# A small vision tower on one core: the left-out keys' attention in two parts, a product and its maximum in one operation, and more zero products

**Profile.** The page is one execution under the profiler, slowest core; times in us unless marked ns, Lnnn a source line. Parts: engine busy times, 40 slices in busy tenths (PEclk is TensorE's granted clock), DMA queues, the critical chain, the costliest instruction groups (busy, mean ns, idle before and its releaser), DMA issues.

```text
span 342.2 us, 6092 instructions
## 1 busy us (share of the span) xinstructions
PE 290.7 (85%) x2308; PEld 261.7 (76%) x2308; DVE 258.2 (75%) x711; ACT 208.5 (61%) x493; POOL 14.3 (4%) x39
## 2 busy tenths in 40 slices
PE   8999989889898999999978136299769889999991
PEld 7979568889898999999967024177546579999991
DVE  1355778889888888888676898987668679888851
ACT  1063575665676776868459397886032777777750
POOL 0530000000000000000010004100000000000000
PEclk9999999999999999999999555599987999999996
DMA  7990024505142240300000000004100035542401
GB/s 250 296 284 3 0 73 186 192 13 181 51 144 98 98 162 2 107 3 0 2 0 2 0 2 2 0 0 160 57 1 2 0 99 170 161 155 91 93 2 47
DMA packets 10572, 27.27 MB, mean 80 GB/s; under 512 B 1368, under 2 KB 2216, under 8 KB 10544
## 3 DMA queue, kind: packets, MB, share of 16 engines
q1 hardware_dynamic: 10096, 26.20, 23.6%
q0 software_dynamic: 448, 0.69, 0.7%
HBM read 26.44 MB, written 0.45 MB: 79 GB/s over the span
## 4 chain that ended last, share of the span: by engine, by line
PE 49%; DVE 28%; ACT 12%; issue 3%; DMA 3%; SPq 1%; DVEq 0%; ACTq 0%
PE bank L600 21%; PE bank L659 7%; PE bank L580 5%; ACT hid_hi L1037 4%; PE bank L644 3%; PE bank L642 3%; DMA score_area<-w_l_dram 3%; DVE hidden_area L1358 3%; DVE fc_lo L1339 2%; ACT fc_hi L1013 2%; DVE hid_lo L1363 2%; PE bank L873 2%; DVE pj_parts L1342 2%; ACT pj_parts L1015 1%; DVE bn L1259 1%
## 5 line engine op out<-in xcount | busy, mean ns | idle before, releaser
L1037 ACT ACTIVATE hid_hi<-hidden_area 128x260 fp32r<-128x260 f32 x144 | 55.6, 422 | 45.4 <-DVE hidden_area L1358 44.5
L600 PE MATMUL bank<-hid_hi,pj_parts 128*128 128x260 f32 x288 | 76.9, 288 | 4.8 <-DVE hid_lo L1363 4.8
L1363 DVE TENSOR_TENSOR hid_lo<-hidden_area,hid_hi 128x260 fp32r<-128x260 f32 x144 | 56.3, 427 | 10.2 <-ACT hid_hi L1037 0.8
L600 PEld LDWEIGHTS bank<-hid_hi,pj_parts 128*128 128x128 f32 x288 | 54.1, 188 | 6.7 <-DVE hid_lo L1363 6.0
L1030 ACT ACTIVATE hidden_area<-bank 128x260 f32<-128x260 f32 x144 | 48.4, 377 | 4.7 <-PE bank L644 4.1
L600 PE MATMUL bank<-xt_hi,fc_hi 128*128 128x260 f32 x144 | 41.6, 289 | 1.6 <-ACT hidden_area L1028 1.3
L644 PE MATMUL bank<-xt_lo,fc_lo 128*128 128x260 f32 x144 | 41.3, 287 | 0.0
L659 PE MATMUL bank<-hid_hi,pj_parts 128*128 128x260 f32 x144 | 40.7, 283 | 0.0
L600 PE MATMUL bank<-hid_lo,pj_parts 128*128 128x260 f32 x144 | 40.7, 282 | 0.0
L659 PE MATMUL bank<-hid_lo,pj_parts 128*128 128x260 f32 x144 | 40.7, 282 | 0.0
L600 PE MATMUL bank<-xt_lo,fc_hi 128*128 128x260 f32 x144 | 40.7, 282 | 0.0
(11 more groups left out here) (293 smaller groups left out, 544.8 us busy)
## 6 DMA issues: line engine op xcount, KB each, us to landing
raw_area<-fc_dram SPq DMA_DIRECT2D x8, 768.0 KB, 4.3
raw_area<-pj_dram SPq DMA_DIRECT2D x8, 576.0 KB, 5.4
xn<-comb_dram SPq DMA_DIRECT2D x12, 260.0 KB, 3.2
raw_area<-fc_dram SPq DMA_DIRECT2D x6, 512.0 KB, 4.1
embed_area<-embed_in_dram SPq DMA_DIRECT2D x8, 352.0 KB, 6.3
hidden_area<-comb_dram SPq DMA_DIRECT2D x9, 260.0 KB, 3.2
raw_area<-pj_dram SPq DMA_DIRECT2D x6, 384.0 KB, 4.4
score_area<-w_l_dram SPq DMA_DIRECT2D x1, 576.0 KB, 9.7
```

What stands on the lines that cost most here:

```text
L600: mm = pe.matmul(out, lhs[a], rhs[b], start=start and n == 0, stop=stop and n == 2, skip_group_check=True)
L1037: act.activation(hid_hi[:, x % 3, tok], hid_w[:, x % 2, tok], ACT.Copy).then_inc(hid_hi_ready[y], 1)
L1363: dve.tensor_tensor(hid_lo[:, x % 3, tok], hid_w[:, x % 2, tok], hid_hi[:, x % 3, tok].bitcast(F32), ALU.subtract).then_inc(hid_lo_ready[y ...
```

**Starting point.**

| what | value |
|---|---|
| time, median of 3 runs | 344.35 us (344.24 to 344.67) |
| the profiled execution, its own time | 344.05 us |
| its span in the trace | 342.2 us |
| PE busy | 290.7 us (85%) |
| DVE busy | 258.2 us (75%) |
| ACT busy | 208.5 us (61%) |
| mean granted TensorE clock | 0.932 |

**Task.**

```python
# first attention, per image, S = 65 tokens
attn = jnp.einsum('bqd,bkd->bqk', q, k) * 0.1
attn = attn * attn + attn
attn_out = jnp.einsum('bqk,bkd->bqd', attn, v)
out = jnp.einsum('bsd,ed->bse', attn_out, Wo) * 0.1
...
# second attention: 12 heads of 16
attn, kv_scale = fq_act(attn)             # needs the minimum and maximum of the whole tensor
attn = int_softmax(attn, kv_scale)        # polynomial times a power of two, over its sum
out = jnp.einsum('bhnm,bhmd->bhnd', attn, v)
out = out.transpose(0, 2, 1, 3).reshape(B, N, C)
out, _ = fq_act(out)                      # minimum and maximum again
out = jnp.einsum('bnc,oc->bno', out, fq_weight(w_proj)) + b_proj
out, _ = fq_act(out)                      # y: minimum and maximum again
```

**Modification.** The weights and the left-out exponentials of the last product of `times_v` become float32r, in two parts that lie in one tile of 102 rows: ScalarE's rounded copy in rows 0 to 37, and what the rounding left (`e_last_lo`, a subtraction on VectorE) in rows 64 to 101. `v_last` holds the values twice to match. So the product is one of float32r instead of one of float32. ScalarE copies the 38 rows in one operation instead of two of 6 rows; two small zero products set the rows between beforehand. In `output`, the product by the reciprocal sums and the maximum become one operation. Three times two zero products are added in the first attention (2 and 1 ahead of the groups of each half), and 5 and 4 around y's statistics.

```diff
-LR = 38
+LR = 102
...
-        e_last = hidden_area.take(LR, [4, 128])
+        e_last = hid_lo_words[0:LR, 256:768].rearrange("p (i q) -> p i q", i=4)
...
-        v_last = sb("v_last", [LR, 4, NH, 2, HD + 1])
+        v_last = sb("v_last", [LR, 4, NH, 2, HD + 1], F32R)
...
-        ET_ACT = [4, 8, 12, 16]
+        ET_ACT = [3, 6, 9, 12]
...
                 for j in range(KC):
                     bank = PB[(2, 4)[n] + j]
+                    fill(2 - j, (2, 4)[n] + 1)
...
-                                    for row, n_rows, key, q in ((0, 32, 0, 0), (32, HC, S - 1, 1)):
+                                    for row, n_rows, key, q in ((0, 32, 0, 0), (32, 32, S - 1, 1), (64, 32, 0, 0), (96, HC, S - 1, 1)):
...
                 if c >= 2:
                     pe.wait_ge(et_act, ET_ACT[c - 2])
+                    pe.wait_ge(e_last_lo_ready, c - 1)
...
                 pe.wait_ge(v_last_ready, 4 + 4 * (i + 1))
+                pe.wait_ge(e_last_lo_ready, i + 1)
...
-            fill(36, 6)
+            fill(34, 6)
+            for bank in (0, 2):
+                pe.matmul(PB[bank][:, 256:384], zeros[:, 0:128], zeros[:, 0:128], start=True, stop=True)
...
-            fill(9, 6)
+            fill(14, 6)
             statistics(3, stat_y[:], 6, DC)
-            fill(8, 6)
+            fill(12, 6)
...
-                    for p in (slice(0, HC), slice(32, 32 + HC)):
-                        act.activation(e_last[p, c, :], bank[p, 256:384], ACT.Copy).then_inc(et_act, 1)
+                    act.activation(e_last[0:32 + HC, c, :], bank[0:32 + HC, 256:384], ACT.Copy).then_inc(et_act, 1)
...
+            def e_last_lo(c):
+
+                dve.wait_ge(et_act, ET_ACT[c])
+                n = 32 + HC
+                dve.tensor_tensor(e_last[64:64 + n, c, :], PB[TURN_BANKS[c][1]][0:n, 256:384], e_last[0:n, c, :].bitcast(F32),
+                                  ALU.subtract).then_inc(e_last_lo_ready, 1)
...
             remainder(3)
+            e_last_lo(0)
             exponential(2).then_inc(e_ready, 1)
             exponential(3).then_inc(e_ready, 1)
...
-                    settle(dve.tensor_tensor(o1[lo:lo + PATCH, i], acc[lo:lo + PATCH, :, b, 0:HD],
-                                             o_inv[lo:lo + PATCH, i, :, b].unsqueeze(2).broadcast_to([PATCH, NH, HD]),
-                                             ALU.mult))
+                    settle(dve.tensor_tensor_reduce(o1[lo:lo + PATCH, i], acc[lo:lo + PATCH, :, b, 0:HD],
+                                                    o_inv[lo:lo + PATCH, i, :, b].unsqueeze(2).broadcast_to([PATCH, NH, HD]),
+                                                    1.0, -3.0e38, ALU.mult, ALU.max, stat_o[lo:lo + PATCH, i:i + 1]))
                 dve.wait_ge(dve_done, steps[0])
-                settle(dve.tensor_reduce(stat_o[:, i:i + 1], o1[:, i], XY, ALU.max))
...
+            e_last_lo(1)
             output(0)
+            e_last_lo(2)
...
             output(1)
+            e_last_lo(3)
             output(2)
```

More of the change, by code:

```diff
@@ L333, in build @@
         o_cls_taken = sem("o_cls_taken")
+        e_last_lo_ready = sem("e_last_lo_ready")
         et_act = sem("et_act")
@@ L532, in _ @@
             pool.wait_ge(v1_ones, 2)
-            pool.memset(e_last[:], 0.0).then_inc(e_last_zero, 1)
+            pool.memset(e_last.bitcast(F32), 0.0).then_inc(e_last_zero, 1)
             own = last_mask[:].unsqueeze(2)
@@ L1807, in lay_out @@
         "cls_mask": (feature[:, None, None] + HC * np.arange(KC)[:, None] == column).astype(np.float32),
-        "last_mask": (2 * (np.arange(LR)[:, None] % 32) + (np.arange(LR)[:, None] >= 32) == np.arange(NH)).astype(np.float32),
+        "last_mask": (2 * (np.arange(LR)[:, None] % 32) + (np.arange(LR)[:, None] % 64 >= 32) == np.arange(NH)).astype(np.float32),
     }
```

**Predicted.** TensorE, working without a gap from 228.4 to 242.7 us, was taken as the chain that ends last. Sum: 344.35 - 2.5 - 0.3 - 0.1 + 0.65 = 342.1 us, between 341.2 and 343.4.

**Outcome.** Change in run time: -0.54%.

| | before | after |
|---|---|---|
| time, median of 20 runs each | 344.87 us | 343.24 us |
| range of the runs | 343.82 to 347.20 us | 342.07 to 344.85 us |
| ratio | | 0.9946 (0.993 to 0.9963) |
| span of the profiled execution | 342.2 us | 342.3 us |

By the ratio the change made the kernel faster by 0.54%, that is 1.9 us of 344.87; the medians themselves lie 1.6 us apart. The two profiled executions have the same span all the same, so a reader who compared only these two would say that nothing was gained. So where they differ is read stage by stage.

What follows compares the result with a forecast made beforehand.

Steps and rivals of the forecast that it cites:

- The product: Second attention, left-out product: float32's 0.88 us becomes an estimated 0.19 us in float32r; four together save 2.5 us on TensorE.
- The four subtractions on VectorE: Second attention: some 0.25 us each, falling into VectorE's waits for ScalarE and TensorE; none expected on the path.
- The joined product and maximum: Last output: the separate maximum's 0.35 us goes, the joined operation costs at most 0.1 us more; 0.3 us saved.
- The zero products of the first attention: First attention, TensorE busy throughout: six more zero products at about 0.11 us each are paid in full, 0.65 us.
- The zero products around y's statistics: Around y's statistics, where TensorE waits anyway: the longer fill may hold the clock that is 0.50 there, worth 0.1 us.
- The clock as the way to the other side: Half-clock stretch moves into the second experts' dense products, costs some 3 us, time 345.2 us; chance of slower 0.04.

**Why the prediction was right, and where a step of it missed.**

The main cause of the measured 1.9 us is the left-out keys' product in float32r instead of float32. TensorE was the limit of the second attention before, busy without a gap. This product comes once in each of four rounds, and it fell from 0.88 us to 0.26 to 0.34 us from its start to the start of what follows. One run kept the joined operation and the added zero products of the first attention and of y, and put the product back to float32, and with it the split into two parts, the subtractions and ScalarE's single copy. That kernel took 0.9998 of the time before (0.9971 to 1.0025). The changed kernel took 0.9946 of it (0.993 to 0.9963).

- **The product.** Forecast: 2.5 us off TensorE's list. From the class token's products, which open this part, to the end of the last left-out product it was 14.30 us before and 11.36 us after: 2.94 us less. The mechanism was right and the size 0.4 us too small, by two errors that work against each other. The product itself was put at 0.19 us, by its number of columns from three products of 260 columns in 0.36 us, and takes 0.26 to 0.34 us: that term was about 0.3 us too large. And the sum had nothing for the twelve products ahead of it, which take 1.49 us from their start to the start of the left-out product before and 1.36 us after, in the last round 1.26 us: 0.6 us over the four rounds. Why these get shorter when a float32r product follows, no run here shows.
- **The four subtractions on VectorE.** Forecast: none on the path, because VectorE waits for TensorE in that stage. This step failed. With TensorE's list shorter by 2.9 us VectorE became the limit, three of the subtractions stand in the chain of waits in full and the first one in part, and the last output starts 0.59 us after TensorE's last left-out product instead of 0.04 us. Without the subtractions (the low part then stays zero) the stretch from the class token's products to the output's statistics fell from 13.49 to 12.81 us: they cost 0.68 us. I had compared them with waits of the trace before, and those waits went away with the same change.
- **The joined product and maximum.** Forecast: 0.3 us, in the last output alone. The trace after has two operations of 0.35 and 0.36 us in the last output, each followed by an instruction of 0.07 or 0.08 us that reads the maximum out, and it is 0.24 us shorter than before from its first instruction to the statistics. With TensorE as the limit that is the whole worth: with the float32 product kept, the stretch from the class token's products to the output's statistics went from 16.12 to 15.88 us. With the float32r product beside it, undoing it cost 0.85 us (13.49 to 14.34 us), since all four outputs then lie in VectorE's chain. So the joined operation paid for part of what the subtractions cost. The Trainium skill ("VectorE: DVE Perf Modes", section "Two Vector instructions with no wait between them") says that an operation which also writes out its accumulator is two instructions; the trace shows the two.
- **Together** these terms were forecast at 2.8 us, and the second attention gave 2.63 us (16.12 to 13.49 us). That the two numbers lie so close is luck: what the product gave beyond its term and what the subtractions cost nearly cancelled.
- **The zero products of the first attention.** Forecast: 0.65 us paid in full. Measured 0.54 us (5.58 to 6.12 us), and back to 5.58 us when they were taken out. The mechanism was right. In the chain of waits the last four cost 0.11 us each, as forecast. The first two stand there with 0.38 us, but the products behind them then take 2.60 us instead of 2.90 us, so these two cost only about 0.1 us together.
- **The zero products around y's statistics.** Forecast: 0.1 us won through the clock. After the statistics 0.16 us was won where the clock stayed at 1.00 (4.16 to 4.00 us), but it did so in only three of the six traces that have the added products. Ahead of the statistics they lost 0.3 us in an execution in which the clock fell while they ran. Over the whole stretch from y's products to the first addition to h, the six traces show 7.85 to 8.15 us with the added products, and two show 8.01 and 8.02 us without. So the traces don't bear the 0.1 us out. Four runs without them had a median 0.7 us above four runs of the changed kernel, and that stays open.
- **The clock as the way to the other side.** Forecast as the strongest rival: the stretch at half clock moves into the dense products of the second experts and costs some 3 us. It did move, from 255 to 261 us before to 246 to 250 us in one trace of the changed kernel and 248 to 252 us in the other, and in neither did it go into the second experts. In the first of the two a fall at 48.3 to 51.7 us, which no term of the sum had, cost 1.49 us in the first experts. The same kernel profiled again ran without it, as did every other trace here. With 0.6 us more in the loading and the embedding it hides the whole gain when just the first two traces are compared (342.2 and 342.3 us).

The terms as measured, 2.63 us in the second attention less 0.54 us in the first and y's at zero, sum to 2.1 us. The 20 runs gave 1.9 us, with an interval of 1.3 to 2.4 us, where 2.25 us was forecast. The median of 343.24 us lies 1.1 us above the forecast 342.1 us, and inside its range by only 0.16 us, partly since the kernel before had 344.87 us in these runs, not 344.35 us. A second comparison, of 4 runs against 7, gave more (ratio 0.9895, 0.9859 to 0.9931). Why it is larger stays open; the two intervals only just meet.

**What to carry to other kernels.**

When one engine's list is cut by more than the wait of the next engine, price the new work on the next engine as on the path. A wait seen in the old trace (here 1.76 us of VectorE for the left-out product) shrinks when the engine that is waited for is made faster. Two parts of a change that act on the two engines in turn can't be priced alone: the joined maximum was worth 0.24 us without the other part and 0.85 us with it. And where the clock falls in other places from one execution to the next, compare stretches between two fixed instructions, and take a second trace before a span is believed.

**What the runs showed of the hardware.**

- **The granted clock of one and the same program falls in different places.** The changed kernel's two traces both have a long stretch at 0.50, up to 225.8 and 224.5 us, and the last few us at 0.50. Beside these, one has 0.50 at 48.3 to 51.7 us and 246.2 to 249.7 us, the other at 248.4 to 251.8 us. At 0.50 three float32r products of 260 columns take 0.65 us, 0.217 each, against 0.36 us at 1.00. The Trainium skill ("TensorE: Matmul & The Clock Gate", section "Back-to-back issue gap") gives the number of columns over 1.2 as the gap in ns on the cold array, which makes an estimated 217 ns for 260 columns; the trace agrees.
- **Zero products meant to raise the clock can themselves be the wait.** Ahead of the second attention's transpositions stand 36 of them (34 and two short ones in the changed kernel). Counted from the first exponential on VectorE, the clock was back at 1.00 after 0.2 us in the trace before, and 0.7 us ahead of it in the one after. In both the class token's products started 4.58 us after that exponential, and so they did where the clock came back 0.9 us after it, in the run without the zero products of the first attention. In the run with the float32 product it came back after 1.4 us, and in the one with the separate maximum after 2.3 us, and these products started 4.89 and 5.19 us after it. The chain of waits of the latter shows the row of zero products itself:

```profile
220.75 6.83 PE bank L571 x34
```
